# An attention and feed-forward layer on 8 cores: VectorE's copy between two additions, and the order of low parts in the end part

## The edit

On VectorE, the copy of half 1 of the first row stands between the two additions of a slot, where it stood behind both.

In the end part, GpSimd makes the low of context 1 ahead of those of weights 0 and 1, and that of context 2 ahead of weights 2. On ScalarE the high part of context 1 is copied at the start of the last slot's work, that of weights 0 behind the first square root (`root_h(0)`), and that of weights 2 ahead of context 3's.

```diff
@@ gpsimd
-            for f in range(WRING):
-                low_context(f)
+            def low_first(f):
                 pool.wait_ge(w_hi, f + 1)
                 pool.tensor_tensor(w_part[f][1][:], w_raw[f][:], w_part[f][0][:].bitcast(F32), ALU.subtract).then_inc(w_lo_first, 1)
+
+            low_context(0)
+            low_context(1)
+            low_first(0)
+            low_first(1)
+            low_context(2)
+            low_first(2)
+            low_context(3)
+            low_first(3)
@@ vector
             for k in range(SLOTS):
                 softmax_in(2 * k)
+                if k:
+                    copy_turned(2 * k - 2, 1)
                 softmax_in(2 * k + 1)
                 if k:
-                    copy_turned(2 * k - 2, 1)
                     copy_turned(2 * k - 1, 1)
@@ scalar
             for k in range(SLOTS):
+                if k == SLOTS - 1:
+                    high_context(1)
                 if k:
                     copy_turned(2 * k - 2, 0)
                 exp(2 * k)
@@
                 if k == LATE + 5:
                     high_context(0)
-                if k == SLOTS - 1:
-                    high_context(1)
-                    high_w(0)
             copy_turned(STEPS - 2, 0)
             root_h(0)
+            high_w(0)
             copy_turned(STEPS - 1, 0)
             high_w(1)
@@
             root_h(1)
             affine_h(0)
             high_h(0)
+            high_w(2)
             high_context(3)
-            high_w(2)
             high_w(3)
```

## What the kernel has to compute

```python
x = ln(src) * (1 + scale) + shift            # scale, shift from silu(sin_emb(timestep)) @ W_ada + b_ada
q, k, v = heads(x @ Wq + bq), heads(x @ Wk + bk), heads(x @ Wv + bv)
scores = q @ k.T / sqrt(32) + attention_bias # bias is 16 x 512 x 1024 f32 on each core
scores = where(mask, -inf, scores)
ctx = softmax(scores) @ v
x = x + (ctx @ Wo + bo)
h = ln(x) * g2 + beta2
y = x + gelu2(h @ W1 + b1) @ W2 + b2         # gelu2(z) = z * sigmoid(1.702 z)
out = rotate(y, theta, phi)                  # 4-wide groups, two 2x2 rotations
```

## Baseline

| what | value |
|---|---|
| median of 3 runs | 397.49 us |
| the profiled execution: its own time, its span | 398.17 us, 396.4 us |
| spans of the eight cores | 389.8 to 396.4 us |
| mean granted TensorE clock of the cores | 0.946 (the slowest core) to 0.969 |
| busy: TensorE, VectorE, ScalarE, GpSimd | 333.8, 238.1, 213.3, 180.9 us |
| chain of waits, by engine | PE 55%, DVE 18%, issue 12%, POOL 5%, DMA 4%, ACT 3% |
| VectorE's addition (L749), mean of 64 | 1221 ns |
| a copy of a turned half: ScalarE (L977), VectorE (L756) | 577, 689 ns |
| GpSimd's low of weights (L411), mean of 4 | 2463 ns |
| granted clock from 220 to 262 us, and from 292 to 300 us | 0.88, 0.59 |
| granted clock from 306 to 390 us (feed-forward) | 1.00 |

### One profiled run, no edit

How to read it: one execution, slowest core, us unless ns; L and a number is a source line. 1 busy time by engine, 2 the same in 40 slices (tenths; PEclk the granted TensorE clock), 3 DMA queues, 4 the chain that set the end, 5 groups by cost and what they waited for, 6 DMA issues and landing times.

```text
span 396.4 us, 7143 instructions; the slowest of 8 cores (389.8 to 396.4 us)
## 1 busy us (share of the span) xinstructions
PE 333.8 (84%) x2781; PEld 251.4 (63%) x2781; DVE 238.1 (60%) x419; ACT 213.3 (54%) x361; POOL 180.9 (46%) x100
## 2 busy tenths in 40 slices
PE   6587899898889797888896868696778999999992
PEld 6354687665657575656564445475658888888881
DVE  6657467546756647666656575653655455566447
ACT  4357775677756545546757384634444455444420
POOL 0029997749990589755661059703383000000000
PEclk9779699999999989999999898898979999999998
DMA  7889759645745443445457477102221044430002
GB/s 163 304 252 311 208 147 265 236 121 129 232 133 143 155 145 122 160 117 157 154 160 186 136 189 225 64 2 55 55 59 47 2 107 107 106 106 2 0 0 107
DMA packets 29345, 53.17 MB, mean 134 GB/s; under 512 B 2304, under 2 KB 16128, under 8 KB 29312
## 3 DMA queue, kind: packets, MB, share of 16 engines
q1 hardware_dynamic: 29312, 52.72, 46.4%
HBM read 51.67 MB, written 1.05 MB: 133 GB/s over the span
## 4 chain that ended last, share of the span: by engine, by line
PE 55%; DVE 18%; issue 12%; POOL 5%; DMA 4%; ACT 3%; SPq 1%; DVEq 0%; ACTq 0%; POOLq 0%
PE ps_s L608 11%; PE ps_b L599 10%; PE ps_b L492 8%; DVE row L749 8%; PE ps_s L465 7%; PE ps_b L475 6%; PE ps_b L441 5%; DVE pT L756 4%; DMA wqk_raw<-in_Wq 4%; PE ps_b L435 4%; PE ps_b L511 3%; DVE rbT L771 2%; POOL w_part L411 1%; POOL row L398 1%; DVE out_sb L857 1%
## 5 line engine op out<-in xcount | busy, mean ns | idle before, releaser
L398 POOL TENSOR_TENSOR row<-row,maskneg 128x1024 f32<-128x1024 f32 x64 | 135.9, 2150 | 20.1 <-DMA row<-in_bias 20.0
L749 DVE CUSTOM_DVE_ANT_0 row<-ps_s,row 128x1024 f32<-128x1024 f32 x64 | 75.7, 1221 | 40.2 <-PE ps_s L465 40.2
L475 PE MATMUL ps_b<-ident,row 128*128 128x128 f32 x512 | 74.0, 279 | 29.6 <-DVE pT L756 23.4
L475 PEld LDWEIGHTS ps_b<-ident,row 128*128 128x128 f32 x512 | 55.6, 141 | 64.9 <-issue 35.9
L1007 ACT ACTIVATE row<-row,negmax 128x1024 f32<-128x1024 f32 x64 | 73.4, 1149 | 6.2 <-DVE negmax L749 4.0
L977 ACT COPY pT<-ps_b 128x512 f32<-128x512 f32 x64 | 36.9, 577 | 70.4 <-PE ps_b L475 70.3
L756 DVE COPY pT<-ps_b 128x512 f32<-128x512 f32 x64 | 44.1, 689 | 34.3 <-PE ps_b L475 34.3
L599 PE MATMUL ps_b<-hT,w_part 128*128 128x512 f32 (+1 forms) x240 | 47.3, 348 | 1.4 <-DVE hT L821 1.4
L608 PE MATMUL ps_s<-w_part,u 128*128 128x512 f32 x192 | 46.0, 390 | 0.1
L599 PEld LDWEIGHTS ps_b<-hT,w_part 128*128 128x128 f32 x240 | 39.3, 190 | 7.5 <-DVE hT L821 1.6
L608 PEld LDWEIGHTS ps_s<-w_part,u 128*128 128x128 f32 x192 | 35.9, 188 | 7.7 <-DVE u L877 0.3
(11 more groups left out here) (125 smaller groups left out, 394.1 us busy)
## 6 DMA issues: line engine op xcount, KB each, us to landing
row<-in_bias SPq DMA_DIRECT2D x64, 512.0 KB, 4.7
w_raw<-in_W SPq DMA_DIRECT2D x32, 256.0 KB, 3.9
xin<-in_x SPq DMA_DIRECT2D x4, 512.0 KB, 8.4
ada<-in_W_ada SPq DMA_DIRECT2D x4, 512.0 KB, 13.8
wqk_raw<-in_Wq SPq DMA_DIRECT2D x4, 256.0 KB, 10.1
wqk_raw<-in_Wk SPq DMA_DIRECT2D x4, 256.0 KB, 10.8
wv_raw<-in_Wv SPq DMA_DIRECT2D x2, 512.0 KB, 7.5
wo_raw<-in_Wo SPq DMA_DIRECT2D x1, 1024.0 KB, 8.7
```

What stands on the lines that cost most here:

```text
L398: pool.tensor_tensor(row_at(s)[:], row_at(s)[:], maskneg[:, t, :], ALU.add).then_inc(mask_added, 1)
L475: tr = pe.transpose(ps_pT[half][:, i * P:(i + 1) * P], row_at(s)[:, kt * P:(kt + 1) * P], ident[:])
L749: dve.tensor_tensor_reduce(row_at(s)[:], ps_s[s % 2][:], row_at(s)[:], -1.0, 3.0e38, ALU.add, ALU.min, negmax_at(s)).then_inc(max_done, 1)
```

## Measured

The kernel now needs 8.0% less time.

| what | before | after |
|---|---|---|
| undisturbed runs, us | 396.9 to 398.9 | 365.8 and 365.9 |
| ratio, with its 95% interval | | 0.9197 (0.9157 to 0.9237) |
| span of the profiled execution, slowest core | 396.4 | 364.1 |
| own time of the profiled execution | 398.17 | 365.88 |
| spans of the eight cores | 389.8 to 396.4 | 358.1 to 364.1 |

The kernel is 8% faster, by 32 us. The range of the prediction ended at 370: it missed on the side of too little. The ratio compares undisturbed runs: of the four after, one took 398.5 us with a die at a lower clock, and one 378.7 us with two single cores 14 to 16 us behind the median, and single cores 11 us or more behind stand in 6 of the 12 runs of the three kernels with VectorE's new order and in none of the 27 of the kernels with the old one.

The account below looks back on a forecast made before the run. The prediction took TensorE to be held up in each pair of score steps by VectorE. It summed 15 + 5.5 + 2 = 22.5 us, less about 3, to 19.5 us saved: 378 us, range 370 to 388.

Parts of the forecast that it names:

- The main cause: Score slots: TensorE waits 26 times, 23.4 us in all, for a turned half copied by VectorE; the copy starts 1.15 us earlier.
- the first term: Slots: 0.7 to 1.2 us for each of 15 without a projection, 0.2 us for most others; about 15 us.
- The loss to ScalarE: Slots: second addition ends 0.69 us later, delaying an exponential and ScalarE's copy; next slot's first transposes wait an estimated 0.5 us.
- The second step that failed: the clock: Last product with Wo and late slots: part of the half-speed loss goes with TensorE's idle time; 2 us more.
- The third: what is lost elsewhere: Waits forming at VectorE's chain of contexts and statistics and at ScalarE's exponentials take back about 3 us.
- The end part's term: Products with Wo: waits of 3.40 and 2.87 us should nearly go, as ScalarE's context copies move ahead too; 5.5 us.
- The way to a slower time: All 31 slots: later second addition delays ScalarE by 0.69 us, clock falls more often; about 400.5 us, chance of slower 0.03.

## Afterwards

### Why the prediction was too small

A slot is two of the 64 score steps; a turned half is four 128x128 blocks of a row of scores, transposed by TensorE and copied to SBUF by VectorE or ScalarE; a low is the low part of an operand split in two.

**The main cause, where the prediction was right.** TensorE waited for VectorE's copy of a turned half, which stood behind a second addition it had nothing to do with. With the copy between the additions that wait fell from 23.4 us to 1.7. With this edit alone the kernel took 376.3 and 376.8 us (ratio 0.947), 21.1 of the 32 us. The order in the end part alone gave 8.9 us (ratio 0.978). Both gains had been forecast in kind: the first from the copy's start, one addition of 1.15 us earlier, the second from two waits of 3.40 and 2.87 us for lows that stood behind a low of weights.

**The step that failed most: the size of the first term.** The prediction took 15 us for the slots: 0.7 to 1.2 us for each of 15 slots without a projection, less in the others (0.2 us), because ScalarE's exponential and copy would come later and hold up the next slot by 0.5 us. The slots gave 26.7 us (157.7 + 34.4 against 173.4 + 45.4). About 22.6 us of that is there at full clock (14.8 in slots 1 to 23, from the distances between score products on cores without half speed there, and 42.2 to 34.4 us in slots 24 to 30); the other 4 us are clock, which the prediction had in another term. Two parts were mis-sized.

- The loss to ScalarE hardly happened. TensorE's waiting for ScalarE's copies rose by 1.8 us in the whole kernel (5.8 to 7.6), not by 0.5 us in each slot. A slot without a projection became 1.0 to 1.15 us shorter at full clock (most often 1.14: 6.01 to 4.87 us, from the ends of the second additions of neighbouring slots), practically the whole addition. TensorE starts its next turns only behind the context and the score products of about 1.1 us each, and by then ScalarE's copy was done or nearly so.
- Most slots with a projection gained about 0.5 us each (6.32 to 5.83 us), not 0.2; three, whose transposes had not been cut by a wait, gained nothing. The profile's small wait of 0.30 us was not all that there was: the eight transposes of a row took 1.52 us from start to end when cut by the wait, and 1.03 us when they ran on.

**The second step that failed: the clock.** The prediction gave it 2 us. It is worth more: about 4 us in the slots alone, and about 6 of the 8.8 us that TensorE is busy less (an estimate: its busy time at the lower level fell from 36.1 to 23.1 us, and a product with Wo takes 5.46 us there and 2.98 at the higher one; the rest of the 8.8 is mostly in the transposes that are no longer cut). Three places are seen. In the late slots (24 to 30) the kernel before, with the gaps filled by dummies (transposes whose results nobody needs) and the real transposes starting as late as before, went from 45.4 to 42.2 us and from a clock of 0.85 to 1.00. The second and the last product with Wo took 4.55 and 5.46 us, in part or wholly at half speed, against 2.97 and 2.98 us. And in two places among the earlier slots distances of 7.54 and 6.65 us in the median became 4.87 like their neighbours (these last I only read from the traces; no run isolates them). The clock has two levels in the records, 2.4 GHz and 1.2 GHz, and before the change, besides the start and the very end of the kernel, it fell in slots in which TensorE stood idle again and again for 1.2 to 1.4 us, or for 1.9 us, and behind the waits of 3.40 and 2.87 us. The Trainium skill, page "TensorE: Matmul & The Clock Gate", section "What's actually happening", says that the clock is gated by how busy the engine has been, and that activity releases it. The run with the dummies agrees: more activity, and no time at half speed in the late slots. But the same gaps do not bring the fall each time: with the end part's order alone, which leaves these slots as they were, two cores of eight had none and took 42.2 us.

**The third: what is lost elsewhere.** The prediction took off 3 us for waits at VectorE's chain of contexts and statistics and at ScalarE's exponentials. A loss of this size came, but in another place, so the size was luck: the first product with Wo waits 2.91 us for GpSimd's low of the first context, and then runs at half speed, wholly or in part, on six of eight cores (5.46 us on the slowest). With VectorE's order alone the part from slot 31 on was 4.0 us longer than before. The reason is in GpSimd's row: in four of the last slots it has two masks of about 2.1 us and a low of Wo of 1.3 us, 5.4 us in each, back to back from 211.3 to 233.0 us, and the slots now take 4.9 to 5.1. It also stood idle for 17.0 us just before, waiting for ScalarE's high part of Wo while later masks stood behind in its own order:

```profile
211.26 1.27 POOL L407 TENSOR_TENSOR wo<-wo_raw,wo 128x512 fp32r<-128x512 f32 x1 [16.99 <-ACT wo L1039]
...
212.49 4.25 POOL L398 TENSOR_TENSOR row<-row,maskneg 128x1024 f32<-128x1024 f32 x2
```

In the kernel before the slots took 6.0 to 7.6 us, GpSimd was done in time, and the wait of 22.1 us at the same place cost nothing. That the queue order is what makes it late was read from the trace and not tried. That the half speed behind the wait comes from the wait was tried: with dummy transposes in front, the product took 3.00 us (2.96 to 3.01 on all seven cores with the wait) and the stage from slot 31 on 32.5 us in the median instead of 34.6.

**The end part's term** was 5.5 us of waits; with its share of the clock it measured 8.9 us alone. The listed waits went entirely on the slowest core (0.3 us was left on some), and with them 4.0 us of half speed in the two products, of which part came back behind them: with the end part's order alone the 64 context products there took 3.33 us on core 2, which had been 1.95 before.

**The way to a slower time** (a later second addition delaying ScalarE in all slots, about 400.5 us; 31 x 0.1 us on 397.5 are 400.6) rested on the same half microsecond that wasn't there.

The account, by stages: -15.7 (slots 0 to 23), -11.0 (slots 24 to 30), -4.2 (slot 31 to the feed-forward part: -8.9 by the order there, +4.0 by VectorE's order, and +0.7 that the two together take beyond their sum). That is 30.9 of the 32 us. Against the forecast sum of 19.5 us the 32 are about 12 more: 7.6 of them are the slots at full clock (22.6 for 15), and most of the rest is clock, as far as the stages show.

### What to carry to other kernels

When an engine in the middle of a chain has two long operations and a short one that releases the bounding engine, put the short one first as soon as its input is there, and count the gain as the whole of the listed wait (here 23.4 us listed, about 22.6 gained at full clock); take off a loss downstream only where the timeline shows that the later engine has no slack.

Short waits that recur on TensorE have a second price: look at the granted clock of the same window, and compare equal slots at both levels before sizing the gain. Then ask which engine is nearly full in the shorter slot; here it was GpSimd, with 5.4 us of work for a slot of 4.9.

### What the runs showed of the hardware that I had not expected

- Eight more 128x128 transposes in each of nine slots made the kernel 3.1 us faster (ratio 0.9921): late slots of 7.59 us became 6.01 us. The idle time of TensorE before was never longer than 1.4 us at a time there, and yet the clock fell two or three times on every core. With the same gaps and another order in the end part it did not fall there at all on two cores of eight.
- Without those gaps, in the changed kernel, slots 24 to 30 took 34.4 us on all eight cores, with no time at half speed on any; before, they took 45.4 to 47.0 us, and the cores differed by how often the clock fell.
- Twelve matmuls of 512 columns took 2.98 us at the full clock and 5.46 us when the whole of them ran at the lower level, behind a wait of 2.9 us.
- A small VectorE instruction (128x4) that starts beside a row of GpSimd's masks (2.2 us each, back to back) took 1.4 to 1.9 us on 46 of the 48 profiled cores, and 16.0 us on two, one with VectorE's order alone and one with the dummies ahead of the product. There it ended with the last mask of the row, and that core was 13 us or more behind the others. Core 7 of the latter:

```profile
97.56 16.01 DVE L790 TENSOR_SCALAR poison<-negmax 128x4 f32<-128x4 f32 x1
...
98.90 14.65 POOL L398 TENSOR_TENSOR row<-row,maskneg 128x1024 f32<-128x1024 f32 x7
```

  No run isolates why such late cores came only with VectorE's new order.
